# The front of a two-layer block: transposes between feature stages, copies and values' products in another order

## The diff under test

Every engine's list gets another order; the work itself is the same, but for the bank that the transposes of XD and XN go to (W instead of G).

- TensorE: XD is turned after the first feature stage, XN after the second, both into W, as soon as its banks are empty.
- ScalarE: the copies of the turned XD and XN stand behind the exponentials of the first and second feature stage; the copies of q, k, v stand ahead of XN1 and Z; the middle casts of d stand behind the xn1T copies, mixed with the zT evictions.
- VectorE: the masks stand ahead of the moments of b.
- GpSimd: the bias addition to X2 stands behind the parts of d and waits for the quantised XD of the round.

```diff
 # GpSimd
-                if a is not None:
...
-                    G_.tensor_tensor(X2[:], X2[:], bias0[:, 0, :].unsqueeze(1).to_broadcast([P, TPB, D]),
-                                     ALU.add).then_inc(S["xb_ready"], 1)
                 if d is not None:
...
+                if a is not None:
...
+                    if p is not None:
+                        pool.wait_ge(S["xd_ready"], p + 1)
+                    G_.tensor_tensor(X2[:], X2[:], bias0[:, 0, :].unsqueeze(1).to_broadcast([P, TPB, D]),
+                                     ALU.add).then_inc(S["xb_ready"], 1)
 # ScalarE
-                    for g in range(4):
+                for g in range(4):
+                    if a is not None:
                         features(a, g)
-                    for k in range(DC):
-                        act.wait_ge(S["x_fill"], a * NX + k + 1)
-                        A.copy(xdT[:, k, :], G[:, k, :]).then_inc(S["x_drain"], 1)
-                if p is not None:
-                    for k in range(DC):
-                        act.wait_ge(S["p_fill"], p * NP_ + k + 1)
-                        A.copy(xnT[:, k, :], G[:, k, :]).then_inc(S["p_drain"], 1)
+                    if a is not None and g == 0:
+                        for k in range(DC):
+                            act.wait_ge(S["x_fill"], a * NX + k + 1)
+                            A.copy(xdT[:, k, :], W[:, k, :]).then_inc(S["x_drain"], 1)
+                    if p is not None and g == 1:
+                        for k in range(DC):
+                            act.wait_ge(S["p_fill"], p * NP_ + k + 1)
+                            A.copy(xnT[:, k, :], W[:, k, :]).then_inc(S["p_drain"], 1)
                 if d is not None:      # the hi casts of d
...
+                if p is not None:      # the copies of q, k, v, from behind Z to here
...
                 if b is not None:      # XN1, Z
...
-                if d is not None:
-                    for m in range(4):
-                        act.wait_ge(S["r1_ready"], d * 4 + m + 1)
-                        A.copy(parts[:, 1, m, :], rc[:, m, :]).then_inc(S["mid_ready"], 1)
                 if b is not None:      # the xn1T copies
...
-                    for k in range(DC):
+                for m in range(4):
+                    if d is not None:
+                        act.wait_ge(S["r1_ready"], d * 4 + m + 1)
+                        A.copy(parts[:, 1, m, :], rc[:, m, :]).then_inc(S["mid_ready"], 1)
+                    if b is not None and m % 2:
+                        k = m // 2
                         act.wait_ge(S["b_fill"], b * NB_ + DC + k + 1)
 # VectorE
-                if b is not None:
-                    outgoing_moments(b)
                 if a is not None:
                     for h in range(H0):
                         mask(a, h)
+                if b is not None:
+                    outgoing_moments(b)
 # TensorE
+            def turned_w(free, src, fill):
+                for k in range(DC):
+                    if free:
+                        at_least(pe, S[free[0]], free[1] + k + 1)
+                    transposes(W[:, k, :], src, k).then_inc(S[fill], 1)
...
+                w_free = ("w_drain", b * NW + W_OUT) if b is not None else None
                 if a is not None:
                     features(a, 0)
+                    pe.wait_ge(S["xd_ready"], a + 1)
+                    turned_w(w_free, XD, "x_fill")
+                    w_free = ("x_drain", a * NX)
                 if d is not None:      # columns of q, k
...
                     features(a, 1)
+                if p is not None:
+                    pe.wait_ge(S["xn_ready"], (p + 1) * TPB)
+                    turned_w(w_free, XN, "p_fill")
+                    w_free = ("p_drain", p * NP_)
...
                     features(a, 3)
-                    pe.wait_ge(S["xd_ready"], a + 1)
-                    turned(free, XD, "x_fill")
-                    free = ("x_drain", a * NX)
-                if p is not None:
-                    pe.wait_ge(S["xn_ready"], (p + 1) * TPB)
-                    turned(free, XN, "p_fill")
-                if a is not None:
+                    pe.wait_ge(S[w_free[0]], w_free[1] + DC)
                     for h in range(H0):
                         windows(a, h)
```

More of the change, by code:

```diff
@@ L329, in _ @@
                         G_.tensor_tensor(parts[:, 2, m, :], rc[:, m, :], parts[:, 1, m, :], ALU.subtract).then_inc(S["lo_ready"], 1)
+                if a is not None:
+                    if it == 1:
+                        pool.wait_ge(S["w_load"], 16 * LOADS_W)
+                        G_.tensor_tensor(bias0[:, 0, :], bias0[:, 0, :], bias0[:, 1, :], ALU.add).then_inc(S["bias_ok"], 1)
+                        pool.wait_ge(S["bias_ok"], 1)
+                    pool.wait_ge(S["x2_load"], 16 * (a + 1))
+                    if p is not None:
+                        pool.wait_ge(S["xd_ready"], p + 1)
+                    G_.tensor_tensor(X2[:], X2[:], bias0[:, 0, :].unsqueeze(1).to_broadcast([P, TPB, D]),
+                                     ALU.add).then_inc(S["xb_ready"], 1)
                 if p is not None and p + 1 < NB:
@@ L361, in _ @@
                         A.copy(parts[:, 0, m, :], rc[:, m, :]).then_inc(S["hi_ready"], 1)
+                if p is not None:
+                    for m in range(2 * DC):
+                        act.wait_ge(S["p_fill"], p * NP_ + DC + m + 1)
+                        A.copy(qkT[:, m, :], G[:, m % 2, :]).then_inc(S["p_drain"], 1)
+                    for u in range(2):
+                        act.wait_ge(S["p_fill"], p * NP_ + 3 * DC + u + 1)
+                        A.copy(v0[:, p % 2, 2 * u:2 * u + 2, :].rearrange("p t c -> p (t c)"),
+                               G[:, u, :]).then_inc(S["p_drain"], 1)
                 if b is not None:
@@ L673, in _ @@
                             pe.wait_ge(S["p_drain"], p * NP_ + DC + m - 1)
+                        elif free:
+                            pe.wait_ge(S[free[0]], free[1] + m + 1)
                         columns(G[:, m % 2, :], wqkv, m * P, xnT, "p_fill")
```

## The computation

```python
xn = layernorm(x)
# layer 0: linear attention in blocks of 32 tokens, 8 heads, plus a quantised product
q, k, v = split(xn @ w_qkv.T)
qp, kp = elu(q @ proj) + 1, elu(k @ proj) + 1      # per head, 128 features
num = qp @ (kp.T @ v);  z = 1 / (qp @ kp.sum + 1e-8)
xd, wd = mx_fp6(xn), mx_fp6(weight)                # blocks of 32 with one scale
x = x + (num * z) @ w_out.T + b_out + xd @ wd.T + bias
# into layer 1: what its attention and its experts read
xn1 = layernorm(x)
z1 = layernorm(xn1) * g1 + beta1
q, k, v = rope(z1 @ Wq + bq), rope(z1 @ Wk + bk), z1 @ Wv + bv   # q, k stored as three bf16 parts
logits = xn1 @ Wr
```

## Where the time went without the edit

| | |
|---|---|
| median of 3 runs | 4616.81 us (4616.56 to 4619.07) |
| profiled execution, its time / its span | 4626.26 / 4624.5 us |
| mean granted TensorE clock | 0.959 of full speed |
| busy over the span: PE, DVE, ACT, POOL | 4221.0, 3267.1, 2670.8, 409.1 us |
| 260 to 300 us: PE, DVE, ACT, POOL busy of 40 us; granted clock | 33.03, 29.50, 18.41, 15.90 us; 0.84 |
| 300 to 340 us: the same | 33.16, 30.38, 21.69, 17.21 us; 0.88 |

### One profiled run, no edit

The page is one execution under the profiler, slowest core; times in us unless marked ns, Lnnn a source line. Parts: engine busy times, 40 slices in busy tenths (PEclk is TensorE's granted clock), DMA queues, the critical chain, the costliest instruction groups (busy, mean ns, idle before and its releaser), DMA issues. The chain is left out here.

```text
span 4624.5 us, 70156 instructions
## 1 busy us (share of the span) xinstructions
PE 4221.0 (91%) x23643; PEld 1849.4 (40%) x23944; DVE 3267.1 (71%) x5315; ACT 2670.8 (58%) x5129; POOL 409.1 (9%) x370
## 2 busy tenths in 40 slices
PE   6888725999999999999999999999998899999999
PEld 3665501222222222222222222222223788876666
DVE  6877557999999999999999999999990011112111
ACT  4445302777777777777777777777776222222222
POOL 1233464000000000000000000000000100011110
PEclk8989856999999999999999999999999999999999
DMA  4222356000001200001300000000002755531111
GB/s 144 74 92 78 105 115 157 12 3 4 3 3 24 55 2 4 2 3 22 57 3 4 2 3 4 2 3 4 3 3 92 244 192 191 191 121 61 53 51 37
DMA packets 216336, 256.22 MB, mean 55 GB/s; under 512 B 39408, under 2 KB 187120, under 8 KB 214416
## 3 DMA queue, kind: packets, MB, share of 16 engines
q1 hardware_dynamic: 206064, 221.64, 16.6%
q0 software_dynamic: 9888, 30.04, 2.1%
HBM read 180.57 MB, written 70.78 MB: 54 GB/s over the span
## 5 line engine op out<-in xcount | busy, mean ns | idle before, releaser
L1199 DVE TENSOR_REDUCE a_MX<-a_MP 128x1 f32<-128x512 f32 x4096 | 2631.5, 685 | 144.9 <-PE a_MP L1073 84.2
L1171 ACT ACTIVATE a_PT<-a_ST 128x512 f32<-128x512 f32 x4096 | 2108.4, 605 | 810.4 <-PE a_ST L1092 519.3
L1106 PE MATMUL a_OT<-a_PT,a_VG 128*32 128x512 f32 x8192 | 1093.9, 606 | 1.2 <-ACT a_PT L1171 0.9
L1092 PE MATMUL a_ST<-a_QS,a_KS 128*128 128x512 bf16 x3795 | 1033.4, 383 | 56.9 <-ACT a_PT L1171 23.6
L1073 PE MATMUL a_MP<-a_KS,a_QS 64*128 64x512 bf16 x4096 | 817.0, 396 | 153.8 <-DVE a_MX L1199 105.7
L1073 PEld LDWEIGHTS a_MP<-a_KS,a_QS 64*128 64x128 bf16 x4096 | 196.9, 93 | 1403.3 <-DVE a_MX L1199 1341.0
L1092 PEld LDWEIGHTS a_ST<-a_QS,a_KS 128*128 128x128 bf16 x4096 | 319.9, 98 | 551.4 <-ACT a_PT L1171 279.3
L1398 ACT ACTIVATE e_hT<-e_up,e_BF 128x256 f32<-128x256 f32 x312 | 147.9, 474 | 411.8 <-PE e_up L1351 411.7
L1351 PE MATMUL e_up<-e_xT,e_WF 128*128 128x256 f32 x1248 | 323.9, 383 | 0.8 <-DVE e_xT L1408 0.8
L1360 PE MATMUL e_dn<-e_WP,e_hT 128*128 128x256 f32 x1248 | 321.9, 381 | 0.0
L1106 PEld LDWEIGHTS a_OT<-a_PT,a_VG 128*32 128x32 f32 x8192 | 161.4, 108 | 235.9 <-ACT a_PT L1171 215.9
(11 more groups left out here) (220 smaller groups left out, 2820.8 us busy)
## 6 DMA issues: line engine op xcount, KB each, us to landing
e_WF<-Wfc SPq DMA_DIRECT2D x39, 1024.0 KB, 5.0
e_WP<-Wproj SPq DMA_DIRECT2D x39, 1024.0 KB, 7.1
a_QS<-scr_qparts SPq DMA_DIRECT2D x384, 32.0 KB, 7.4
a_KS<-scr_kparts SPq DMA_DIRECT2D x48, 256.0 KB, 11.8
scr_xs<-f_zero SPq DMA_DIRECT2D x1, 9984.0 KB, 33.0
e_XS<-scr_xs SPq DMA_DIRECT2D x39, 256.0 KB, 2.7
scr_ys<-e_Y SPq DMA_DIRECT2D x39, 256.0 KB, 2.1
f_X<-x SPq DMA_DIRECT2D x16, 512.0 KB, 4.6
```

What stands on the lines that cost most here:

```text
L1092: T.matmul(ST[:, c % SBANKS, :], KS[j][:, h, u * P:(u + 1) * P], QS[j][:, bass.ds((b * HG + h) * BLK, BLK)], start=True, stop=True).then_i ...
L1106: last = T.matmul(OT[w, :], VG[j][:, u, w], PT[:, (HG * u + h) % RING, :], start=u == 0, stop=u == KT - 1)
L1171: nc.scalar.activation(PT[:, c % RING, :], ST[:, c % SBANKS, :], ACT.Exp, scale=SOFT_SCALE).then_inc(S["exp_done"], 1)
L1199: V.reduce_max(MX[:, side, x:x + 1], bank(e + side), AX.X).then_inc(S["mp_free"], 1)
```

## A guess before measuring

TensorE, running each front round in fixed order, was taken to set the 68.35 us period. Gains of 5.4 + 2 - 1 = 6.4 us in five rounds (32 us) plus 14 us made 46 us: forecast 4571 us, range 4552 to 4594.

## Timing with the edit

The kernel needs nearly the same time, 0.47% less.

| | before | after |
|---|---|---|
| median of 5 runs | 4616.81 us (4614.84 to 4619.07) | 4594.20 us (4592.06 to 4599.60) |
| profiled execution, its time / its span | 4626.26 / 4624.5 us | 4594.20 / 4592.4 us |
| mean granted TensorE clock | 0.959 | 0.961 |
| busy PE, DVE, ACT, POOL | 4221.0, 3267.1, 2670.8, 409.1 us | 4210.3, 3259.6, 2664.0, 413.8 us |

The ratio is 0.9953, 95% interval 0.9938 to 0.9967: 22.6 us less, half of the 46 us that were forecast. The two traces differ by 4624.5 - 4592.4 = 32.1 us; but the traced execution of the kernel before took 9.5 us more than its median, that of the changed kernel just its median, so the trace of before may show rounds longer than they commonly are. Of these 32.1 us, 31.8 lie in the front: its last products for the values end at 578.58 + 3.66 = 582.24 us before and at 546.82 + 3.66 = 550.48 us after.

What follows compares the result with a forecast made beforehand.

Steps and rivals of the forecast that it cites:

- TensorE's 3.69 us wait for the copy of the turned XD: TensorE ahead of the XN transposes: turning XD and XN into W between feature stages removes this 3.69 us wait.
- About 5.4 us gained: TensorE up to the last mask of a full round: it starts near 312.2 instead of 317.62 us.
- The new wait: TensorE after two windows: it now waits about 3 us for VectorE, listed under what is given back.
- Moving the middle casts behind the xn1T copies: ScalarE's order behind the masks: takes some 2 us of TensorE's 3.13 us wait for xn1T.
- The 1 us given back: Per round: new TensorE wait, XN1 and Z after query and value copies, GpSimd's bias addition before rstd; about 1 us.
- The rival: Round tail: XN1, Z, denominators, divisions behind the copies lose 2 us in each of eight rounds, 4633 us; slower 0.07.
- Net 6.4 us a round: Each of five rounds with all four blocks: 5.4 + 2 - 1 = 6.4 us gained, 32 us together.
- The three others some 14 us: The three other rounds with features have part of the gain, some 14 us together.

## Afterwards

### Why the forecast had the direction right and the size wrong

The main cause of the gain is one move on ScalarE: the four middle casts (the second bf16 part of the rotated queries and keys), which stood between the denominators and the copies of the turned XN1, now stand behind these copies, so that TensorE waits less for them. With this order undone and all the rest of the change kept, the kernel took 4627.62 us, 1.0007 (0.9997 to 1.0016) of the kernel before; with this order alone it took 0.9899 (0.9884 to 0.9915), against 0.9953 (0.9938 to 0.9967) for the whole change. By trace, too, this order alone is faster, 4582.7 against 4592.4 us. So the rest of the change, taken together, costs time; no run separates its parts further.

The forecast was 46 us, five rounds with all four blocks at 6.4 us and three others at 14 us together. By trace the rounds gained 30.5 us: 26.9 us in the five and 3.6 us in the three. Two steps failed, the gain ahead of the masks and the three other rounds. Point by point:

- TensorE's 3.69 us wait for the copy of the turned XD was to go, and the windows were to stand right behind the last features. The wait went, but that alone saved no time. The transposes in W and their copies alone, on the kernel before, made it a little slower, 1.0017 (1.0008 to 1.0026). TensorE ran two windows earlier and then stood for the masks, 5.52 us there and 3.49 us in the changed kernel, where the masks come ahead of the moments.
- "About 5.4 us gained" up to the last mask in each full round. This step failed. By trace it was 1.0 us in one round and 3.7 us in the next, 2.4 us on average. The six windows behind the new wait took 8.55 and 7.46 us by turns, where 0.97 us each had been reckoned, and the values' products still took 5.41 us in every second round. The new wait was foreseen, about 3 us, but its effect on the windows behind it was not in the sum. With windows 2 and 3 in two more banks the wait fell to 1.70 + 0.34 us and the kernel to 4573.48 us, 0.9890 (0.9875 to 0.9904) of before. By trace that gave the five full rounds 14.5 us, close to the 5 x (5.4 - 2.4) = 15 us that this step had missed.
- Moving the middle casts behind the xn1T copies was to take some 2 us of TensorE's 3.13 us wait for them. The wait fell by 1.7 us, to 1.44 us, and this was worth more than its length: the tail behind the masks gained 5.1 and 4.0 us, where 2 - 1 = 1 us had been counted. Putting the casts back cost 5.2 us a round, of which the longer wait is 2.1 us. Much of the rest is TensorE's clock. With the casts back and a wait of 3.52 us, the granted clock of the tail was 0.73 and 0.81 by turns, the gate's products took 3.42 and 3.37 us and the XD products 5.93 and 5.50 us. In the changed kernel, after 1.44 us, the clock was 1.00 and 0.88, the gate's products took 1.85 us and the XD products 3.69 and 5.38 us. With the copies as late as with the casts back, but TensorE kept at work with 24 transposes of the identity, the gate was back at 1.85 us and each full round 1.9 us shorter. That leaves 5.2 - 2.1 - 1.9 = 1.2 us a round that no run assigns; with that extra work the XD products (5.39 us) and the values' products (5.41 us) still ran slow in every full round, and not by turns as in the changed kernel. By the medians the extra work gained 1.0007 - 0.9970 = 0.0037, about 17 us; by the traces 4627.5 - 4615.4 = 12.1 us.
- The 1 us given back held, among others, GpSimd's bias addition ahead of the next rstd. By trace it cost nothing: the addition ended at 327.25 us, and the rstd began at 328.77 us, when VectorE's variance had come.
- The rival, that XN1 and Z behind the copies of q, k, v stretch the tail, was named as the way to a slower kernel. It came true in part. In the full rounds the wait stays at 1.44 us, where the casts moved alone leave 0.39 us. In the round after them, where no new block comes in, TensorE waits 3.89 us for XN1 and 2.35 us for its copies and then runs the gate in 3.42 us; that round took 57.7 us, with the casts moved alone 49.7 us. The five full rounds differ by 308.0 - 303.5 = 4.5 us, this one by 8.0 us.
- "Net 6.4 us a round" for the five full rounds: by trace (334.9 - 308.0) / 5 = 5.4 us. That it came near is luck, as two errors in it cancelled: 2.4 instead of 5.4 us ahead of the masks, 4.6 instead of 1 us behind them. (Both are against rounds of 68.35 us; the first and the last of the five took 65.8 and 64.1 us before.)
- "The three others some 14 us" failed too, and it is the largest miss in the sum: 1.3, 0.9 and 1.4 us. No row had been given for it. In the first two of them ScalarE's exponentials held TensorE up, with waits of up to 4.14 us in both traces, and in the first also VectorE's division, with 3.40 us.
- Between the 30.5 us that the rounds gained by trace and the 22.6 us of the medians 7.9 us are left. They may lie with the traced execution of before, 9.5 us above its median; with one trace of each kernel this stays open.

On the clock the Trainium skill, "TensorE: Matmul & The Clock Gate", section "What's actually happening", says: "the default state is throttled, and activity releases the throttle." This case's traces agree: the gate's products take 3.42 us behind 3.52 us of idle time and 1.85 us when 2.78 us of transposes fill most of that time.

### What to carry to other kernels

When an engine that paces a stage waits for a copy, look first at what stands ahead of that copy in the copier's own list: moving four casts that TensorE did not need, 0.9899 of the time before, gained more than the whole rearrangement, 0.9953. A wait taken from ahead of a double-buffered stage comes back inside it unless the consumer of the buffers moves too; ask what the consumer is doing then, and whether idle banks can take more of the work. Price a wait on TensorE with the products behind it, as its clock can fall there, and a sum over full rounds should not be scaled to the first and last ones.

### What the runs showed of the hardware

Filling a wait with 24 transposes whose result nobody reads made the kernel faster, 0.9970 against 1.0007 of the kernel before. What TensorE waited for came no earlier, 4.62 against 4.61 us behind the transposes of XN1; the granted clock of the stretch was 0.89 against 0.73 and 0.81.

The other surprise is on VectorE. In the kernel before, the bias addition of GpSimd ran from 251.94 to 255.14 us, and one step of the quantiser took four times as long as the next one of the same size. POOL and DVE before:

```profile
251.94 3.20 POOL L319 TENSOR_TENSOR f_X<-f_X,f_bias 128x1024 f32<-128x1024 f32 x1 [7.44 <-DMA f_X<-x]
252.97 2.72 DVE L421 TENSOR_SCALAR f_QT<-f_QT 128x1024 uint32<-128x1024 uint32 x1
255.73 0.69 DVE L422 TENSOR_SCALAR f_QT<-f_QT 128x1024 f32<-128x1024 f32 x1
```

After, with the bias addition behind the quantiser, the same step on DVE:

```profile
308.92 0.69 DVE L425 TENSOR_SCALAR f_QT<-f_QT 128x1024 uint32<-128x1024 uint32 x1
```

The Trainium skill, "Trainium Architecture — The Big Picture", section "What this means for kernel authors", says that VectorE and GpSimd share a port pair to SBUF under an exclusive lock. The trace agrees: the step ended at 255.69 us, 0.55 us behind GpSimd's addition, and the addition itself took 3.20 us, against 2.35 us behind the quantiser in the changed kernel. With only the casts moved, the two met differently from round to round. Where the addition ended ahead of the step before this one, at 247.60 us, that step took 1.22 us and this one 0.69 us; where it began 0.11 us ahead of that step, at 308.73 us, that step took 3.32 us instead.

Up to 0.49 us of these 2 us stood on TensorE's path in the kernel before: GpSimd's subtractions ahead of the middle casts wait for the quantised XD, and ScalarE waited 0.49 us for the last of them ahead of the xn1T copies.
